# A third buffer pair for the split halves of the factor layer, with ScalarE rounding three halves ahead

## The chip, the cores and the metric

The kernel runs on one core of a Trainium2 chip. The metric is the device time of one execution in microseconds (us), taken as the median of several runs. PE is TensorE, ACT is ScalarE, DVE is VectorE, POOL is GpSimd, SP is SyncE, which here issues all transfers.

## The reference

Two layers with residuals, over x of 16 x 512 x 512 (float32). The first one makes its rank-8 factors from a conditioning vector through a small network; the second is a recurrence over 512 steps in time.

```python
c = layernorm(cond) * ln_gamma + ln_beta            # 16 x 512
h = gelu(c @ W1 + bias1)                            # 16 x 512
w = h @ W2 + bias2                                  # W2: 512 x 16384 (32 MB)
a1, b1, a2, b2 = split(w, 4)                        # each 16 x 512 x 8
mid = gelu(x @ base_down + (x @ a2) @ b2.T)
x = x + x + mid @ base_up.T + (mid @ b1) @ a1.T
next_h = tanh(x[:, t] @ Wx + b + h @ Wh)            # 512 steps
x = x + hs
```

The weights W2 go only into a product of 16 rows; what they cost is their 32 MB of transfer and their preparation.

## The kernel before

The program has three parts, one after the other. First comes the factor layer (the product h @ W2), then chunk -1 (the dense products of the first 32 time steps, with the preparation of the recurrent weights), then 16 chunks of 32 recurrent steps in which the dense products of the next chunk lie beside the recurrence. The change touches the first part alone.

**The factor layer** takes W2 in 32 *halves* of 512 columns (HALVES = 32), each a transfer of 1 MB into one of four slots of the ring `work` (RING = 4). Two halves make one factor tile. For precision each half is held as two numbers, a rounded one (HI) and the rest (LO), in a buffer pair of the tuple `w2_s`. Two such pairs exist, in tiles that are free at this time, `act_s` for even halves and `mid_s` for odd ones. For a half n the steps are:

- SP, `load_w2(n)`, line 337: the transfer into slot n % 4. From half 4 on it waits until the LO part of half n - 4 is written, as that is the last read of the slot. SP issues in program order; ahead of half 4 stands the load of base_up, ahead of half 6 that of base_down, and between half 27 and half 28 the 16 loads of x (line 288).
- ACT, `w2_high(n)`, line 432: the rounding of the half into HI (I call it high n). It waits for the transfer, for the HI matmuls of half n - 2 (`row_hi`) and for the LO part of half n - 2 (`w2_lo`).
- DVE, `w2_low(n)`, line 606: the subtraction that makes LO (low n). It waits for high n and for all matmuls of half n - 2.
- PE, line 823: four matmuls on HI and four on LO, into a bank of `bulk` that alternates between two.
- ACT, line 464: the copy of the bank into `wrow` (copy n), for which PE waits before it uses the bank again for half n + 2.

After two halves PE transposes the row (`spread`, line 812), DVE sums and adds the bias (`factor`, lines 623 and 630), for some tiles PE turns the result (line 800), ACT rounds it (`factor_high`, line 451) and DVE subtracts (`split_factor`, line 637).

Every engine takes its instructions in the order in which they are written. ACT's loop at step n is: high n + 2; at steps 5 to 8 a part of base_up (line 458); at odd n from 5 on, `factor_high` of tile n // 2 - 2; then copy n. DVE's loop at step n is: low n; at steps 5 to 8 a part of base_up (line 613); at even n `factor` of tile n // 2 - 2, at odd n `split_factor` of the same tile. So at an odd step DVE's subtraction on a factor stands ahead of low n + 1, and waits for a rounding that stands behind high n + 2 on ACT.

The tile `wx_s` gets the weights Wx only in chunk -1 (line 503).

Of the kernel before, what the change touches and what calls it, by code (L numbers as in the profile page):

```python
# [25 lines left out]
HI, LO = 0, 1  # L26
# [61 lines left out]
def build(nc: bass.Bass, x, cond, down, up, gamma, beta, w1, bias1, w2, bias2, wx, wh, b, y):  # L88
# [10 lines left out]
    HALVES = 2 * 4 * KT  # L99
    assert COLS == 512 and GB * RANK * REPS == P and NC % 2 == 0 and KT == 4 and TC == 32  # L100

    with ExitStack() as ctx:
        def sb(name, shape, dt=F32):
            return ctx.enter_context(nc.sbuf_tensor(name, shape, dt))
# [4 lines left out]
        def sem(name):  # L109
            return ctx.enter_context(nc.semaphore(name))  # L110
# [4 lines left out]
        wx_s = sb("wx_s", [P, 2, KT, D], F32R)  # L115
# [9 lines left out]
        RING = 4  # L125
        work = sb("work", [P, RING + 2, KT * 512])
# [8 lines left out]
        act_s = sb("act_s", [P, 2, KT, COLS], F32R)  # L135
        mid_s = sb("mid_s", [P, 2, KT, COLS], F32R)
# [22 lines left out]
        w_scale, fwd, inv = scl[:, 0:1], scl[:, 1:2], scl[:, 2:3]  # L159
        bs = sb("bs", [P, KT])  # L160

        w2_s = (act_s, mid_s)
        w1_f = work[:, RING, :].rearrange("p (k n) -> p k n", k=KT)

        wrow = work[0:2 * B, 5, :].rearrange("b (s n) -> b s n", s=2)
# [50 lines left out]
        w2_hi = sem("w2_hi")  # L216
        w2_lo = sem("w2_lo")
        row_hi = sem("row_hi")
        row_mm = sem("row_mm")
# [74 lines left out]
        def plan(rank, first, shares):  # L294
            items = dense_items(KT, rank)
            parts = portions([1 if p >= 0 else 0.5 for _, _, p in items], shares)
            ends = {max(i for i, it in enumerate(items) if it[0] == m): m for m in range(KT)}
            starts = {min(i for i, it in enumerate(items) if it[0] == m): m for m in range(KT)}
            at = {m: first + next(n for n, (a, z) in enumerate(parts) if a <= i < z) for i, m in ends.items()}
            by_slot = {first + n: range(*part) for n, part in enumerate(parts)}  # L300
            return items, by_slot, starts, ends, at
# [119 lines left out]
        def _(act):  # L421
# [4 lines left out]
            def w2_high(n):  # L426

                act.wait_ge(w2_in[n % RING], 16 * (n // RING + 1))
                if n >= 2:
                    act.wait_ge(row_hi, n - 1)  # L430
                    act.wait_ge(w2_lo, n - 1)
                nc.scalar.copy(w2_s[n % 2][:, HI].rearrange("p k n -> p (k n)"), work[:, n % RING, :]).then_inc(w2_hi, 1)  # L432

            w2_high(0)

            act.wait_ge(hT_mm, 1)
            act.wait_ge(vT_done, 1)
            for m in range(KT):
                h1 = bulk[:, 1, m * B:(m + 1) * B]
                nc.scalar.activation(hT[:, m, :], h1, ACT.Gelu, bias=vT[:, 2, m:m + 1])  # L440
                last = nc.scalar.activation(h_s[:, m, HI, :], h1, ACT.Gelu, bias=vT[:, 2, m:m + 1])
            last.then_inc(hT_done, 1)
            w2_high(1)

            def factor_high(n):

                act.wait_ge(fac_done, n + 1)
                src, dst = factor_views(n)
                if W2_TILES[n][0] in (0, 3):
                    act.wait_ge(fac_tr, turned_count(n))  # L450
                nc.scalar.copy(dst[:, HI], src).then_inc(fac_hi, 1)

            for n in range(HALVES):
                if n + 2 < HALVES:
                    w2_high(n + 2)
                if RING < n <= RING + KT:
                    act.wait_ge(up_tr, n - RING)
                    nc.scalar.copy(up_s[:, HI, n - RING - 1], bulk[:, 4 + (n - RING - 1) % 2, :]).then_inc(up_hi, 1)
                if n >= 5 and n % 2:
                    factor_high(n // 2 - 2)  # L460
                act.wait_ge(row_mm, n + 1)
                if n >= 4:
                    act.wait_ge(fac_mm, n // 2 - 1)
                nc.scalar.copy(wrow[:, n // 2 % 2, n % 2 * 512:n % 2 * 512 + 512],
                               bulk[0:2 * B, 2 + n % 2, :]).then_inc(row_done, 1)
                if n == RING + 2:
                    act.wait_ge(stage_in[0], 16)
                    nc.scalar.copy(down_s[:, HI], stage[:, 0]).then_inc(w_hi, 1)
# [78 lines left out]
        def _(dve):  # L547
# [52 lines left out]
            def w2_low(n):  # L600

                dve.wait_ge(w2_hi, n + 1)
                if n >= 2:
                    dve.wait_ge(row_mm, n - 1)
                dst = w2_s[n % 2].rearrange("p s k n -> p s (k n)")
                nc.vector.tensor_tensor(dst[:, LO], work[:, n % RING, :], dst[:, HI].bitcast(F32),  # L606
                                        ALU.subtract).then_inc(w2_lo, 1)

# [24 lines left out]
            def split_factor(n):  # L633
# [3 lines left out]
                nc.vector.tensor_tensor(dst[:, LO], src, dst[:, HI].bitcast(F32), ALU.subtract).then_inc(fac_split, 1)  # L637

            w2_low(0)
            dve.wait_ge(hT_done, 1)  # L640
            nc.vector.tensor_tensor(h_s[:, :, LO, :], hT[:], h_s[:, :, HI, :].bitcast(F32),
# [124 lines left out]
        def _(pe):  # L766
# [12 lines left out]
            for m in range(KT):  # L779
                for k in range(KT):  # L780
                    last = nc.tensor.matmul(bulk[:, 1, m * B:(m + 1) * B], w1_f[:, k, m * P:(m + 1) * P], cT[:, k, :],
                                            start=(k == 0), stop=(k == KT - 1))
            last.then_inc(hT_mm, 1)

            def turn_up(k):

                if k == 0:
                    pe.wait_ge(stage_in[1], 16)
                if k >= 2:
                    pe.wait_ge(up_split, k - 1)  # L790
                for n in range(KT):
                    last = nc.tensor.transpose(bulk[:, 4 + k % 2, n * P:(n + 1) * P],
                                               stage[:, 1, n, k * P:(k + 1) * P], ident[:])
                last.then_inc(up_tr, 1)

            def turn(n):

                pe.wait_ge(fac_done, n + 1)
                for g in range(GROUPS):
                    last = nc.tensor.transpose(turned(n)[:, g * P:(g + 1) * P],  # L800
                                               fac[:, n % 2, g].rearrange("p e b r -> p (e b r)"), ident[:])
                last.then_inc(fac_tr, 1)

            def spread(n):


                pe.wait_ge(row_done, 2 * n + 2)
                if n >= 2:
                    pe.wait_ge(fac_split, n - 1)
                wv = wrow[:, n % 2, :].rearrange("b (d r) -> b d r", r=RANK)  # L810
                for r in range(RANK):
                    last = nc.tensor.transpose(rec[:, n % 2, r * 2 * B:(r + 1) * 2 * B], wv[:, :, r],
                                               ident[0:2 * B, 0:2 * B])
                last.then_inc(fac_mm, 1)

            pe.wait_ge(h_split, 1)
            for n in range(HALVES):
                for part, ready, done in ((HI, w2_hi, row_hi), (LO, w2_lo, row_mm)):
                    pe.wait_ge(ready, n + 1)
                    if part == HI and n >= 2:  # L820
                        pe.wait_ge(row_done, n - 1)
                    for k in range(KT):
                        last = nc.tensor.matmul(bulk[0:2 * B, 2 + n % 2, :], h_s[:, k].rearrange("p s b -> p (s b)"),  # L823
                                                w2_s[n % 2][:, part, k, :], start=(part == HI and k == 0),
                                                stop=(part == LO and k == KT - 1))
                    last.then_inc(done, 1)
                if n >= 3 and n % 2:
                    spread(n // 2 - 1)
                if n >= 4 and n % 2 == 0 and W2_TILES[n // 2 - 2][0] in (0, 3):
                    turn(n // 2 - 2)  # L830
                if RING <= n < RING + KT:
                    turn_up(n - RING)
# [12 lines left out]
            def dense(stage_plan, i, banks, w_s, src, rank_f, done):  # L845

                items, _, starts, ends, _ = stage_plan
                m, k, p = items[i]
                if p >= 0:
                    a, w = PASSES[p]  # L850
                    mm = nc.tensor.matmul(bulk[:, banks[m], :], w_s[:, w, k, m * P:(m + 1) * P], src[:, a, k, :],  # L851
                                          start=(i in starts), stop=(i in ends), skip_group_check=True)
                else:
                    mm = nc.tensor.matmul(bulk[:, banks[m], k * GC:(k + 1) * GC],  # L854
                                          rank_f[:, -1 - p, k, m * P:(m + 1) * P], rank_s[:, k * GC:(k + 1) * GC],
                                          start=False, stop=(i in ends), skip_group_check=True)
                if i in ends:
                    mm.then_inc(done, 1)
# [18 lines left out]
            def chunk(c, par, recur=True, bulk_on=True, y_on=True):  # L877
# [3 lines left out]
                for t in range(TC):  # L881
# [41 lines left out]
                    for i in MID[1].get(t, ()):  # L923
                        m, _, p = MID[0][i]
                        if p == -1 and m == 0:
                            pe.wait_ge(rank_done, 2 * nxt + 1)
                        dense(MID, i, BANK_MID, down_s, act_s, b2_s, mid_mm)
# [48 lines left out]
```

## Time and profile before

| | us |
|---|---|
| median of 3 runs | 1421.26 |
| lowest and highest run | 1417.79, 1422.94 |
| the profiled execution, its own time | 1420.18 |
| its span in the profile | 1418.2 |
| outside its span | 2.0 |
| PE busy | 1320.6 (93%) |
| DVE busy | 971.4 (68%) |
| ACT busy | 690.9 (49%) |

A profile describes one execution. Each row of a timeline gives the start of an instruction or a group of like ones, its duration, the engine, the line, what it writes and reads, and in brackets how long the engine stood idle before it and what released it. Rows marked SPq are the issue of transfers. The factor layer lasts to about 165 us, where low 31 ends.

### The profile page before, as it was taken

How to read it: one execution, taken by the hardware profiler on the slowest of the kernel's cores; microseconds unless marked ns; L12 is line 12 of the kernel's file. 1: busy time of each engine (PE TensorE's matmuls, PEld its weight loads, DVE VectorE, ACT ScalarE, POOL GpSimd, SP SyncE). 2: the span in 40 equal slices, each digit the busy share in tenths (PEclk: the TensorE clock that was granted, in tenths of full speed). 3: DMA queues.
4: the chain of work that ended last, by engine and by line, in shares of the span. 5: the costliest groups of instructions: out<-in, count | busy, mean ns of one | idle time of the engine just before them, and what ended most of it. 6: DMA issues, size and time to landing. Idle time of an engine off the chain costs nothing.

```text
span 1418.2 us, 49800 instructions
## 1 busy us (share of the span) xinstructions
PE 1320.6 (93%) x20524; PEld 1069.6 (75%) x20524; DVE 971.4 (68%) x3757; ACT 690.9 (49%) x2483; POOL 241.0 (17%) x525
## 2 busy tenths in 40 slices
PE   6677799999999999999999999999999999999996
PEld 3333488878887888787888888787888788878864
DVE  5577665777677767776767777777767776767564
ACT  4565435454545544545445454545454545454442
POOL 0100011121121112121212121212111121212111
PEclk9787799999999999999999999999999999999998
DMA  9577601030211111211112120202121212101011
GB/s 320 186 240 206 204 5 29 4 51 11 41 23 32 32 32 32 33 32 32 32 30 34 20 45 9 48 10 47 17 37 27 32 32 32 32 2 32 3 32 31
DMA packets 292273, 75.66 MB, mean 53 GB/s; under 512 B 273072, under 2 KB 273088, under 8 KB 292048
## 3 DMA queue, kind: packets, MB, share of 16 engines
q1 hardware_dynamic: 292048, 72.49, 23.1%
q8 instruction: 162, 2.65, 0.9%
q14 instruction: 63, 0.52, 0.2%
HBM read 55.68 MB, written 16.78 MB: 51 GB/s over the span
## 4 chain that ended last, share of the span: by engine, by line
PE 79%; DVE 8%; ACT 5%; issue 3%; DMA 3%; SPq 0%; DVEq 0%; ACTq 0%; POOLq 0%; POOL 0%
PE bulk L851 40%; PE rec L872 27%; PE bulk L840 7%; PE bulk L854 4%; DMA work<-in_L_cond_W_dram 3%; ACT hf L485 2%; DVE act_s L606 2%; DVE act_s L691 2%; PE bulk L823 2%; DVE z L665 1%; DVE mid_s L606 1%; ACT rec L472 1%; ACT act_s L494 1%; DVE hs L673 1%; DVE hs L670 0%
## 5 line engine op out<-in xcount | busy, mean ns | idle before, releaser
L872 PEld LDWEIGHTS rec<-hs,wh_s 128*128 128x128 f16 x16352 | 444.9, 96 | 141.1 <-DVE hs L673 111.0
L485 ACT ACTIVATE hf<-z,scl 128x32 f32<-128x32 f32 x1024 | 273.4, 314 | 556.2 <-DVE z L665 552.0
L872 PE MATMUL rec<-hs,wh_s 128*128 128x32 f16 x16352 | 497.5, 177 | 22.9 <-ACT rec L472 17.9
L665 DVE TENSOR_REDUCE z<-rec 128x32 f32<-128x96 f32 x1024 | 230.3, 256 | 195.5 <-PE rec L872 186.4
L415 POOL TENSOR_TENSOR work<-work,hf 128x64 f32<-128x64 f32 x352 | 156.3, 444 | 691.6 <-DVE hs L673 691.6
L670 DVE TENSOR_SCALAR hs<-hf 128x32 f16<-128x32 f32 x1024 | 181.9, 178 | 100.6 <-ACT hf L485 100.5
L673 DVE SCALAR_TENSOR_TENSOR hs<-hf,hs 128x32 f16<-128x32 f32 x1024 | 197.0, 192 | 35.3
L851 PE MATMUL bulk<-act_s,down_s 128*128 128x512 f32 x768 | 217.9, 407 | 0.0
L851 PE MATMUL bulk<-mid_s,up_s 128*128 128x512 f32 x768 | 215.6, 407 | 0.0
L851 PE MATMUL bulk<-act_s,wx_s 128*128 128x512 f32 x768 | 203.4, 404 | 0.0
L472 ACT ACTIVATE rec<-work 128x32 f32<-128x32 f32 x1008 | 181.6, 210 | 0.0
L851 PEld LDWEIGHTS bulk<-act_s,wx_s 128*128 128x128 f32 x768 | 136.0, 188 | 24.2
L851 PEld LDWEIGHTS bulk<-mid_s,up_s 128*128 128x128 f32 x768 | 132.7, 188 | 19.0
L851 PEld LDWEIGHTS bulk<-act_s,down_s 128*128 128x128 f32 x768 | 131.7, 188 | 17.8
L415 POOL TENSOR_TENSOR stage<-stage,hf 128x64 f32<-128x64 f32 x160 | 72.4, 453 | 303.9 <-DVE hs L673 303.9
L840 PE MATMUL bulk<-act_s,a_s 128*128 128x256 f32 x384 | 74.6, 342 | 7.1 <-DVE act_s L691 7.1
L823 PE MATMUL bulk<-act_s,h_s 128*32 128x512 f32 x128 | 47.6, 511 | 33.0 <-DVE act_s L606 25.3
L840 PEld LDWEIGHTS bulk<-act_s,a_s 128*128 128x128 f32 x384 | 61.6, 234 | 9.7 <-issue 8.3
L823 PEld LDWEIGHTS bulk<-act_s,h_s 128*32 128x32 f32 x128 | 14.3, 130 | 55.9 <-DVE act_s L606 34.8
L432 ACT CAST act_s<-work 128x2048 fp32r<-128x2048 f32 x16 | 30.4, 1903 | 51.8 <-DVE act_s L606 27.0
L823 PE MATMUL bulk<-mid_s,h_s 128*32 128x512 f32 x128 | 43.5, 485 | 11.5 <-DVE mid_s L606 11.5
L840 PE MATMUL bulk<-mid_s,b_s 128*128 128x256 f32 x384 | 53.3, 289 | 0.0
(126 smaller groups left out, 1088.4 us busy)
## 6 DMA issues: line engine op xcount, KB each, us to landing
work<-in_L_cond_W_dram SPq DMA_DIRECT2D x33, 1024.0 KB, 5.6
work<-in_x_dram SPq DMA_DIRECT2D x256, 64.0 KB, 3.6
out_dram<-work SPq DMA_DIRECT2D x256, 64.0 KB, 2.3
stage<-in_L_cond_base_up_dram SPq DMA_DIRECT2D x1, 1024.0 KB, 17.4
stage<-in_L_cond_base_down_dram SPq DMA_DIRECT2D x1, 1024.0 KB, 11.8
stage<-in_L_cond_Wx_dram SPq DMA_DIRECT2D x1, 1024.0 KB, 14.4
stage<-in_L_cond_Wh_dram SPq DMA_DIRECT2D x1, 1024.0 KB, 13.9
bias2T<-in_L_cond_bias_dram SPq DMA_DIRECT2D x4, 16.0 KB, 3.6
```

What stands on the lines that cost most here:

```text
L415: nc.gpsimd.tensor_tensor(xs, xs, hf[:, t % 4], ALU.add).then_inc(sum_done, 1)
L472: nc.scalar.activation(R[f][:, :, PARTS, :], xw[:, par].rearrange("p k (b t) -> p k b t", t=TC)[:, f * HT:(f + 1) * HT, :, t], ACT.Copy).t ...
L485: nc.scalar.activation(hf[:, t % 4, half], z[:, half], ACT.Tanh, scale=inv).then_inc(tanh_done, 1)
L606: nc.vector.tensor_tensor(dst[:, LO], work[:, n % RING, :], dst[:, HI].bitcast(F32), ALU.subtract).then_inc(w2_lo, 1)
L665: nc.vector.tensor_reduce(z[:, f * HT:(f + 1) * HT], R[f].rearrange("p m j b -> p m b j"), AX.X, ALU.add).then_inc(z_done, 1)
L670: nc.vector.tensor_scalar(hs[:, half, 0, :], hf[:, t % 4, half], H_SCALE, None, ALU.mult).then_inc(hi_done, 1)
L673: nc.vector.scalar_tensor_tensor(out=hs[:, half, 1, :], in0=hf[:, t % 4, half], scalar=H_SCALE, in1=hs[:, half, 0, :], op0=ALU.mult, op1=A ...
L823: last = nc.tensor.matmul(bulk[0:2 * B, 2 + n % 2, :], h_s[:, k].rearrange("p s b -> p (s b)"), w2_s[n % 2][:, part, k, :], start=(part == ...
L840: last = nc.tensor.matmul(bulk[:, out_bank, g * GC:(g + 1) * GC], fac_s[:, w, k, g, :], src[:, a, k, g * GC:(g + 1) * GC], start=(k == g = ...
L851: mm = nc.tensor.matmul(bulk[:, banks[m], :], w_s[:, w, k, m * P:(m + 1) * P], src[:, a, k, :], start=(i in starts), stop=(i in ends), ski ...
L854: mm = nc.tensor.matmul(bulk[:, banks[m], k * GC:(k + 1) * GC], rank_f[:, -1 - p, k, m * P:(m + 1) * P], rank_s[:, k * GC:(k + 1) * GC], s ...
L872: last = nc.tensor.matmul(R[fo][:, m, 0:PARTS, :], wh_s[:, q, k, n * P:(n + 1) * P], hs[:, k, :, :], start=(m == k == q == 0), stop=(k == ...
```

## The change

The tuple `w2_s` gets a third pair, the tile `wx_s`. Half n now uses pair n % 3. ACT makes high 1 and high 2 ahead of its loop, and at step n of the loop it makes high n + 3 instead of high n + 2. The waits for reuse of a buffer are moved to half n - 3 on ACT and on DVE. The ring of four slots, the waits of the transfers, PE's and DVE's order and all that follows half 31 stay.

```diff
-        w2_s = (act_s, mid_s)
+        w2_s = (act_s, mid_s, wx_s)
...
             def w2_high(n):
 
                 act.wait_ge(w2_in[n % RING], 16 * (n // RING + 1))
-                if n >= 2:
-                    act.wait_ge(row_hi, n - 1)
-                    act.wait_ge(w2_lo, n - 1)
-                nc.scalar.copy(w2_s[n % 2][:, HI].rearrange("p k n -> p (k n)"), work[:, n % RING, :]).then_inc(w2_hi, 1)
+                if n >= 3:
+                    act.wait_ge(row_hi, n - 2)
+                    act.wait_ge(w2_lo, n - 2)
+                nc.scalar.copy(w2_s[n % 3][:, HI].rearrange("p k n -> p (k n)"), work[:, n % RING, :]).then_inc(w2_hi, 1)
...
             last.then_inc(hT_done, 1)
             w2_high(1)
+            w2_high(2)
...
             for n in range(HALVES):
-                if n + 2 < HALVES:
-                    w2_high(n + 2)
+                if n + 3 < HALVES:
+                    w2_high(n + 3)
...
             def w2_low(n):
 
                 dve.wait_ge(w2_hi, n + 1)
-                if n >= 2:
-                    dve.wait_ge(row_mm, n - 1)
-                dst = w2_s[n % 2].rearrange("p s k n -> p s (k n)")
+                if n >= 3:
+                    dve.wait_ge(row_mm, n - 2)
+                dst = w2_s[n % 3].rearrange("p s k n -> p s (k n)")
...
-                                                w2_s[n % 2][:, part, k, :], start=(part == HI and k == 0),
+                                                w2_s[n % 3][:, part, k, :], start=(part == HI and k == 0),
```

What ACT does at the start of its loop, before the change (high 1, then step 0 to step 3; w2_in0 to w2_in3 are the transfers into the four slots, row_mm the matmuls of a half, the copies of line 464 into `work` are copy n):

```order
L432 CAST mid_s<-work 128x2048 [waits w2_in1]
L432 CAST act_s<-work 128x2048 [waits w2_lo,row_hi,w2_in2]
L464 COPY work<-bulk 32x512 [waits row_mm]
L432 CAST mid_s<-work 128x2048 [waits w2_lo,row_hi,w2_in3]
L464 COPY work<-bulk 32x512 [waits row_mm]
L432 CAST act_s<-work 128x2048 [waits w2_lo,row_hi,w2_in0]
L464 COPY work<-bulk 32x512 [waits row_mm]
```

The same place on ACT after the change (its line numbers are one higher from here on):

```order
L432 CAST mid_s<-work 128x2048 [waits w2_in1]
L432 CAST wx_s<-work 128x2048 [waits w2_in2]
L432 CAST act_s<-work 128x2048 [waits w2_lo,row_hi,w2_in3]
L465 COPY work<-bulk 32x512 [waits row_mm]
L432 CAST mid_s<-work 128x2048 [waits w2_lo,row_hi,w2_in0]
L465 COPY work<-bulk 32x512 [waits row_mm]
L432 CAST wx_s<-work 128x2048 [waits w2_lo,row_hi,w2_in1]
```

High 2 has no wait for a buffer any more, copy 0 now stands behind the rounding from slot 3 instead of slot 2, and copy 1 behind the rounding from slot 0 (half 4), which is the first slot to be filled a second time.

What ACT does at the end of its loop, before the change (high 28 of step 26 from slot 0, step 27, 28 and 29, then steps 30 and 31; the rounding of line 451 is `factor_high`):

```order
L432 CAST act_s<-work 128x2048 [waits w2_lo,row_hi,w2_in0]
L464 COPY work<-bulk 32x512 [waits fac_mm,row_mm]
L432 CAST mid_s<-work 128x2048 [waits w2_lo,row_hi,w2_in1]
L451 CAST b_s<-fac 128x256 [waits fac_done]
L464 COPY work<-bulk 32x512 [waits fac_mm,row_mm]
L432 CAST act_s<-work 128x2048 [waits w2_lo,row_hi,w2_in2]
L464 COPY work<-bulk 32x512 [waits fac_mm,row_mm]
L432 CAST mid_s<-work 128x2048 [waits w2_lo,row_hi,w2_in3]
L451 CAST a_s<-rec 128x2x128 [waits fac_tr,fac_done]
```

The same place on ACT after the change (high 28 of step 25 first):

```order
L432 CAST mid_s<-work 128x2048 [waits w2_lo,row_hi,w2_in0]
L452 CAST b_s<-fac 128x256 [waits fac_done]
L465 COPY work<-bulk 32x512 [waits fac_mm,row_mm]
L432 CAST wx_s<-work 128x2048 [waits w2_lo,row_hi,w2_in1]
L465 COPY work<-bulk 32x512 [waits fac_mm,row_mm]
L432 CAST act_s<-work 128x2048 [waits w2_lo,row_hi,w2_in2]
L452 CAST b_s<-fac 128x256 [waits fac_done]
L465 COPY work<-bulk 32x512 [waits fac_mm,row_mm]
L432 CAST mid_s<-work 128x2048 [waits w2_lo,row_hi,w2_in3]
L465 COPY work<-bulk 32x512 [waits fac_mm,row_mm]
L452 CAST a_s<-rec 128x2x128 [waits fac_tr,fac_done]
```

The rounding ahead of which a `factor_high` stands waiting is now that of an even half (slots 0 and 2) instead of an odd one, and the `factor_high` of step 29 has no rounding of a half in its own step ahead of it any more.

## Rows read from the trace of the kernel before

**Rows 1.** Busy time by engine in two stretches; granted PE clock, DMA share, GB/s last

```profile
100.00:120.00 20.00, 15.04 (x65) 7.46 (x64) 12.76 (x18) 12.62 (x13) 0.00 (x0) 0.89 0.80 254
...
400.00:1400.00 1000.00, 975.26 (x16710) 817.22 (x16709) 703.17 (x2988) 491.69 (x1988) 191.25 (x431) 0.98 0.17 28
```

**Rows 2.** Waits in the stretch 66 to 125 us: total, times, longest

```profile
DVE b_s L637 <- ACT b_s L451: 12.7, 5, 3.0
...
DVE a_s L637 <- ACT a_s L451: 5.0, 2, 2.6
```

**Rows 3.** Timeline of the stretch 84 to 95 us, steps 14 to 16

```profile
85.14 2.28 DVE L606 TENSOR_TENSOR act_s<-work,act_s 128x2048 fp32r<-128x2048 f32 x1
...
87.45 3.71 SPq L337 DMA_DIRECT2D work<-in_L_cond_W_dram  x2
...
87.53 1.90 ACT L432 CAST act_s<-work 128x2048 fp32r<-128x2048 f32 x1 [2.30 <-DVE act_s L606]
...
88.49 2.28 DVE L606 TENSOR_TENSOR mid_s<-work,mid_s 128x2048 fp32r<-128x2048 f32 x1
...
91.60 1.90 ACT L432 CAST mid_s<-work 128x2048 fp32r<-128x2048 f32 x1 [1.60 <-PE bulk L823]
...
93.81 0.42 DVE L637 TENSOR_TENSOR b_s<-rec,b_s 128x256 fp32r<-128x256 f32 x1 [3.04 <-ACT b_s L451]
94.15 2.28 DVE L606 TENSOR_TENSOR act_s<-work,act_s 128x2048 fp32r<-128x2048 f32 x1
```

**Rows 4.** Transfers issued from 66 to 125 us; the last figure is us from issue to landing

```profile
work<-in_L_cond_W_dram SPq DMA_DIRECT2D x13, 1024.0 KB, 5.5
```

**Rows 5.** The same for single loads, issued from 53 to 60 us and from 82 to 84 us

```profile
work<-in_L_cond_W_dram SPq DMA_DIRECT2D x1, 1024.0 KB, 5.3
...
work<-in_L_cond_W_dram SPq DMA_DIRECT2D x1, 1024.0 KB, 6.2
```

**Rows 6.** The load of half 8, issued when low 4 ended (window 30 to 35 us)

```profile
work<-in_L_cond_W_dram SPq DMA_DIRECT2D x1, 1024.0 KB, 9.1
```

**Rows 7.** Timeline from 31 to 46 us: low 4, high 7, low 6

```profile
31.09 2.29 DVE L606 TENSOR_TENSOR act_s<-work,act_s 128x2048 fp32r<-128x2048 f32 x1 [2.68 <-ACT act_s L432]
...
39.87 1.90 ACT L432 CAST mid_s<-work 128x2048 fp32r<-128x2048 f32 x1 [0.23 <-DMA work<-in_L_cond_W_dram]
...
43.23 2.28 DVE L606 TENSOR_TENSOR act_s<-work,act_s 128x2048 fp32r<-128x2048 f32 x1
```

**Rows 8.** DVE from 68 to 131 us: low 10, low 12, low 24

```profile
68.23 2.29 DVE L606 TENSOR_TENSOR act_s<-work,act_s 128x2048 fp32r<-128x2048 f32 x1
...
76.85 2.28 DVE L606 TENSOR_TENSOR act_s<-work,act_s 128x2048 fp32r<-128x2048 f32 x1
...
128.08 2.28 DVE L606 TENSOR_TENSOR act_s<-work,act_s 128x2048 fp32r<-128x2048 f32 x1
```

**Rows 9.** The end of the layer on DVE: low 23, 26, 27 and 28, split_factor 12, low 31

```profile
122.80 2.30 DVE L606 TENSOR_TENSOR mid_s<-work,mid_s 128x2048 fp32r<-128x2048 f32 x1
...
136.41 2.28 DVE L606 TENSOR_TENSOR act_s<-work,act_s 128x2048 fp32r<-128x2048 f32 x1
...
139.75 2.28 DVE L606 TENSOR_TENSOR mid_s<-work,mid_s 128x2048 fp32r<-128x2048 f32 x1
...
151.30 2.28 DVE L606 TENSOR_TENSOR act_s<-work,act_s 128x2048 fp32r<-128x2048 f32 x1
...
159.44 0.42 DVE L637 TENSOR_TENSOR a_s<-rec,a_s 128x256 fp32r<-128x256 f32 x1 [2.52 <-ACT a_s L451]
...
163.12 2.29 DVE L606 TENSOR_TENSOR mid_s<-work,mid_s 128x2048 fp32r<-128x2048 f32 x1
```

**Rows 10.** SP's issues around the loads of x

```profile
125.54 12.69 SPq L288 DMA_DIRECT2D work<-in_x_dram  x16
138.27 4.16 SPq L337 DMA_DIRECT2D work<-in_L_cond_W_dram  x4
```

**Rows 11.** ACT at step 26, high 28

```profile
146.00 1.90 ACT L432 CAST act_s<-work 128x2048 fp32r<-128x2048 f32 x1 [9.49 <-DMA work<-in_L_cond_W_dram]
```

## The prediction

> **What bounds the kernel now.** I read the busy time by stretch first. Over the long third part PE is busy 975.26 of 1000 us [rows 1]; the change issues nothing there, so I leave it as it is. In the factor layer no engine is full: of 20 us PE is busy 15.04, DVE 12.76, ACT 12.62, and the transfers run at 254 GB/s [rows 1]. So waits set the pace, and the timeline must say which.
>
> The timeline of one pair of halves shows it [rows 3]. Low 14 ends at 85.14 + 2.28 = 87.42. DVE does `factor` and then low 15 from 88.49, which ends at 90.77. ACT's high 17 waits for low 15 and for PE's HI matmuls of half 15, and starts at 91.60. Behind it stands `factor_high`, and DVE's subtraction on the factor, released by that, starts only at 93.81 after an idle time of 3.04. Low 16 stands behind it and starts at 94.15. So each pair costs two subtractions and the `factor` work on DVE, then a rounding of 1.90 on ACT during which DVE stands still. The waits say the same in total: 12.7 + 5.0 us in 7 pairs, 2.5 us each [rows 2]. From low 12 at 76.85 to low 26 at 136.41 there are 7 such pairs, so one takes 8.51 us [rows 8, 9].
>
> Are the transfers a second limit? A load takes 5.5 us from issue to landing [rows 4], and load n is issued when low n - 4 ends: SP's issue at 87.45 is 0.03 behind the end of low 14 [rows 3]. This is the load of half 18. At present its rounding, high 18, is made at step 16, some 9 us later. The load has landed at 87.45 + 5.5 = 92.95 and nobody waits.
>
> **The change, part by part.**
>
> *What it leaves.* At step n ACT now makes high n + 3, and the wait for reuse is on low n and the HI matmuls of half n: the same two events at the same step as before. DVE's order is the same too. So the lead of a third buffer is spent on ACT's program order, and the stall of 2.5 us per pair stays: at an odd step `factor_high` still stands behind a rounding that can't start before low n has ended. I cost the gain in the steady part at nothing. No instruction is added or removed, only names of buffers change.
>
> *What it adds.* The ring still has four slots. High n + 3 needs load n + 3, issued when low n - 1 ends, so it is wanted one step after its issue. At an odd step, where low n - 1 is an even half, low n ends 90.77 - 87.42 = 3.35 us after low n - 1 [rows 3], but the load lands 5.5 us after its issue [rows 4]. ACT waits there for the transfer, and with it `factor_high`, DVE's split, and low n + 1. PE's HI matmuls, which held high 17 until 91.60, are ready before the load is (87.45 + 5.5 = 92.95), so the two waits don't add up. A pair then takes 2.28 (low even) + 0.03 + 5.5 (landing) + 2.55 (from the start of the rounding to the next even low: 91.60 to 94.15 [rows 3]) = 10.36 us. Even steps have more time: there high n + 3 is wanted some 7.7 us after its issue.
>
> A rule can be set beside this row. The Trainium skill, DMA: Bandwidth & Descriptors, section Anatomy of one DMA, fits a transfer as about 2.0 us fixed plus its bytes at 436 GB/s (for the GpSimd path); as an estimate that is 4.4 us for 1 MB, and each stalled pair would be 1.1 us shorter, so that the whole would end about 9 us below my sum. The same page's Rules for kernel authors say to issue a DMA early and to wait for it late; this change waits for it a step earlier. The row of this kernel, 5.5 us over 13 loads, decides.
>
> *The start.* Loads 4 to 8 come at the rate of the transfers. Load 8 was issued when low 4 ended, 31.09 + 2.29 = 33.38 [rows 7], and landed 9.1 us later, at 42.5 [rows 6]. Step 5 made high 7 at 39.87, and low 6 began 3.36 us later at 43.23 [rows 7]. Now step 5 makes high 8, which can't start before 42.5. Low 6 comes 42.5 - 39.87 = 2.6 us later. To step 9 there are parts of base_up in the loop and the gap between even and odd lows is wide enough for a landing, so the 2.6 is only carried on: low 10 from 68.23 [rows 8] to 70.85.
>
> *The steady part.* Low 10 ends at 73.15, load 14 lands 0.03 + 5.5 later, and low 12 follows 2.55 behind that: 81.2 instead of 76.85 [rows 8]. Six more pairs of 10.36 bring low 24 to 143.4 instead of 128.08 [rows 8], 15.3 late.
>
> *Around the loads of x.* Low 22 is at 81.2 + 5 x 10.36 = 133.0; an even low and the odd one behind it take 139.75 + 2.28 - 136.41 = 5.62 [rows 9], so low 23 ends at 138.6. In the profile that was 122.80 + 2.30 = 125.10 [rows 9]: load 27, and the x loads behind it, are issued 13.5 later. SP needs 12.69 us to issue the x loads, and load 28 waits behind them [rows 10]. It was issued at 138.27, and high 28 began at 146.00 [rows 10, 11]. Both move by 13.5: high 28 at 159.5. Until now high 28 was in step 26 and held up only low 28; lows 26 and 27 (136.41, 139.75 [rows 9]) ran meanwhile. Now it is in step 25, with `factor_high` behind it, and low 26 has to wait: 159.5 + 2.55 = 162.05. This step is the second price.
>
> *The end.* Low 26 ends at 164.35, load 30 waits for it and lands at 169.9. High 30 is in step 27, low 28 follows at 172.45. Low 29 ends 5.62 later, at 178.05. Here is the gain: step 29 has no rounding of a half left, so `factor_high` is ready and DVE's idle time of 2.52 us [rows 9] is gone. Low 30 begins 0.03 + 0.34 (93.81 to 94.15 [rows 3]) later at 178.4, and low 31 ends at 184.05. It was 163.12 + 2.29 = 165.41 [rows 9].
>
> **Sum:** 184.05 - 165.41 = 18.65 us. It is made of 2.6 at the start, 7 stalled pairs of 1.8 to 1.85 on the mean pair (12.8), 6 for high 28 standing ahead of two lows with the late loads behind it, and 2.5 given back at the end. All that follows hangs on low 31 and moves as a whole. On the profiled execution's 1420.18 that gives 1438.8; the median of the runs is 1.1 higher, which gives 1439.9. I say 1440.
>
> **Bounds.** The landing is the one uncertain size. The single loads run from 5.3 to 6.2 us [rows 5]; the 6.2 is one issued 3.4 us behind another and still sharing the engines with it. It counts 8 times (7 pairs and load 30): 5.3 gives 1.6 less, 6.2 gives 5.6 more. PE's waits at a low clock could move the main part by 1 or 2 us either way, and the runs spread over 5 us. The likeliest case's own range is 1433 to 1446.
>
> **The rivals.**
>
> *The transfers are on time after all.* ACT and PE are idle while the load runs, and if it then landed within 3.35 us no pair would stall. What is left is 2.6 at the start, and at the end low 26 at 148.65 + 2.55 = 151.2, load 30 at 153.5 + 3.35, low 28 at 159.4, low 31 done at 171: 5.6 us late, 1427. Against it: no load of the trace is under 5.3 us [rows 5]. 6 in 100.
>
> *The rounding really gets ahead.* If high n + 3 started before low n has ended, DVE's 2.5 us of idle time per pair [rows 2] would vanish. It decides from the point at which `factor_high` is no longer behind a rounding that waits for low n. With some 10 pairs from step 9 on that is 25 us: 1396. For it: the idle time is real and its releaser is that rounding. Against it: the wait in the changed code names low n at step n as before. Another way to the faster side would need the same point. 3 in 100.
>
> *It gets worse than the sum.* With copy n behind a stalled rounding PE could lack its bank for half n + 2, and the HI matmuls of the next odd half, at 1.7 to 1.9 us for four, would hold ACT beyond the landing. PE has 5.5 us for work of about 4.5 us, so this needs about 1 us more for it to show; at 1 to 1.5 us per pair, 8 to 12 us: 1448 to 1452. 8 in 100.
>
> **How the numbers follow.** The likeliest case has 83 in 100. Within 1433 to 1446 I put most of it; to leave no more than 2 in 10 outside, the range given is 1431 to 1447. A measurement of this kernel tells about 0.5%, 7 us, from no change. Slower by more: the likeliest and the worse case, 0.91. Within: the punctual transfers, 0.06. Faster: 0.03.
>
> **What the profile after would show.** At odd steps from 11 on, ACT's idle time before line 432 is released by the transfer, not by DVE, with the rounding 5.5 us behind the end of the even low; even lows are 10.4 us apart between 81 and 143 us; DVE's waits for ACT at line 637 grow to about 4.4 us each. High 28 starts near 159.5, low 31 ends near 184, and from there every event has the same distance to low 31 as before. The prediction is wrong if DVE's waits per pair stay at 2.5 us (then the landing is hidden), if they go to zero (then the order of waits was misread), or if the third part changes its length.

## The result and the profile after

The changed kernel takes 1439.54 us as the median of four runs (1438.29 to 1440.78), the kernel before 1421.04 on the same chips (1417.79 to 1422.94). The ratio is 1.0133 with a 95% interval of 1.0112 to 1.0153: slower by 18.5 us. 1440 was forecast. The profiled execution took 1439.17, 19.0 more than that of before, and its span is 1437.2.

In the rows of the changed kernel line numbers behind the new line of ACT are one higher: 607 is the subtraction of a half, 638 that on a factor, 452 its rounding. The timeline of the same pair, steps 14 to 16, answers to [rows 3] (ACT and DVE in the stretch 92 to 103 us):

```profile
90.71 2.28 DVE L607 TENSOR_TENSOR wx_s<-work,wx_s 128x2048 fp32r<-128x2048 f32 x1
...
93.10 1.90 ACT L432 CAST wx_s<-work 128x2048 fp32r<-128x2048 f32 x1 [2.30 <-DVE wx_s L607]
...
94.06 2.28 DVE L607 TENSOR_TENSOR act_s<-work,act_s 128x2048 fp32r<-128x2048 f32 x1
...
98.48 1.90 ACT L432 CAST act_s<-work 128x2048 fp32r<-128x2048 f32 x1 [3.01 <-DMA work<-in_L_cond_W_dram]
100.29 0.36 ACT L452 CAST b_s<-rec 128x256 fp32r<-128x256 f32 x1
...
100.69 0.42 DVE L638 TENSOR_TENSOR b_s<-rec,b_s 128x256 fp32r<-128x256 f32 x1 [4.35 <-ACT b_s L452]
101.03 2.28 DVE L607 TENSOR_TENSOR mid_s<-work,mid_s 128x2048 fp32r<-128x2048 f32 x1
```

Low 14 starts at 90.71 and ends at 92.99, low 15 ends at 96.34. In the kernel before the rounding of step 15 started 0.8 us behind the end of low 15. Now it is high 18 and starts at 98.48, 2.1 us behind low 15 and 5.49 behind low 14, whose end lets its load be issued; its idle time is ended by the transfer. DVE's subtraction waits 4.35 us instead of 3.04, and low 16 comes at 101.03. The waits of the stretch 66 to 125 us, total, times and longest, answer to [rows 2]:

```profile
DVE b_s L638 <- ACT b_s L452: 17.5, 4, 4.5
...
ACT mid_s L432 <- DMA work<-in_L_cond_W_dram: 8.7, 3, 3.1
...
DVE a_s L638 <- ACT a_s L452: 6.7, 2, 4.4
...
ACT wx_s L432 <- DMA work<-in_L_cond_W_dram: 5.6, 2, 3.0
...
ACT act_s L432 <- DMA work<-in_L_cond_W_dram: 3.0, 1, 3.0
```

Six waits of DVE now take 24.2 us, 4.0 each (the first, of step 9, is still a short one), where seven took 17.7. ACT's waits for transfers are new. The transfers themselves are as fast as in [rows 4] (issues from 66 to 125 us; the last figure is the median in us from issue to landing):

```profile
work<-in_L_cond_W_dram SPq DMA_DIRECT2D x12, 1024.0 KB, 5.4
```

The lows (DVE's subtractions) that the sum was made of, as DVE's timeline has them (low 6, 10, 12, 24, then 26, 28, split_factor 12, low 30, the sum for the next factor, low 31), answer to [rows 7 to 9]:

```profile
45.04 2.29 DVE L607 TENSOR_TENSOR act_s<-work,act_s 128x2048 fp32r<-128x2048 f32 x1
...
70.04 2.28 DVE L607 TENSOR_TENSOR mid_s<-work,mid_s 128x2048 fp32r<-128x2048 f32 x1
...
80.39 2.28 DVE L607 TENSOR_TENSOR act_s<-work,act_s 128x2048 fp32r<-128x2048 f32 x1
...
142.16 2.29 DVE L607 TENSOR_TENSOR act_s<-work,act_s 128x2048 fp32r<-128x2048 f32 x1
...
160.87 2.28 DVE L607 TENSOR_TENSOR wx_s<-work,wx_s 128x2048 fp32r<-128x2048 f32 x1
...
171.12 2.28 DVE L607 TENSOR_TENSOR mid_s<-work,mid_s 128x2048 fp32r<-128x2048 f32 x1
...
176.67 0.42 DVE L638 TENSOR_TENSOR a_s<-rec,a_s 128x256 fp32r<-128x256 f32 x1
177.00 2.28 DVE L607 TENSOR_TENSOR act_s<-work,act_s 128x2048 fp32r<-128x2048 f32 x1
180.10 0.42 DVE L624 TENSOR_REDUCE fsum<-rec 128x128 f32<-128x256 f32 x1 [0.82 <-PE rec L813]
...
181.25 2.29 DVE L607 TENSOR_TENSOR mid_s<-work,mid_s 128x2048 fp32r<-128x2048 f32 x1
```

The layer ends at 183.54 instead of 165.41. Around the x loads SP and ACT answer to [rows 10, 11], first SP:

```profile
137.94 12.92 SPq L288 DMA_DIRECT2D work<-in_x_dram  x16
150.91 15.98 SPq L337 DMA_DIRECT2D work<-in_L_cond_W_dram  x4
```

and ACT at step 25, high 28:

```profile
158.29 1.90 ACT L432 CAST mid_s<-work 128x2048 fp32r<-128x2048 f32 x1 [11.36 <-DMA work<-in_L_cond_W_dram]
```

and DVE behind it, ahead of low 26:

```profile
160.52 0.43 DVE L638 TENSOR_TENSOR b_s<-fac,b_s 128x256 fp32r<-128x256 f32 x1 [12.73 <-ACT b_s L452]
```

The four loads 28 to 31, issued within 4.16 us before, now take 15.98 us to be issued, since loads 30 and 31 wait for lows that stand behind high 28. The recurrent part is the same within 0.1%: in the stretch 400 to 1400 us PE is as busy as in [rows 1] (PE, PE load, DVE, ACT, POOL, then clock and DMA):

```profile
400.00:1400.00 1000.00, 976.82 (x16683) 820.37 (x16679) 707.04 (x2987) 493.56 (x1987) 191.45 (x429) 0.98 0.17 29
```

### The profile page after: what moved, and what is told of

Its sections match the earlier page's. It is cut to its first block, busy times and chain, and to the rows that moved or that the text cites. A ratio compares the mean times of both kernels' runs of the same rounds, so it can differ in the third digit from the quotient of the medians.

```text
span 1437.2 us, 49798 instructions
## 1 busy us (share of the span) xinstructions
PE 1324.1 (92%) x20524; PEld 1073.0 (75%) x20524; DVE 971.9 (68%) x3757; ACT 690.6 (48%) x2483; POOL 240.5 (17%) x525
## 4 chain that ended last, share of the span: by engine, by line
PE 78%; DVE 8%; DMA 5%; ACT 5%; issue 3%; SPq 1%; DVEq 0%; POOLq 0%; POOL 0%; ACTq 0%
PE bulk L852 39%; PE rec L873 27%; PE bulk L841 7%; DMA work<-in_L_cond_W_dram 5%; PE bulk L855 4%; ACT hf L486 2%; DVE act_s L692 1%; DVE z L666 1%; DVE mid_s L607 1%; ACT rec L473 1%; SPq L288 1%; DVE act_s L607 1%; DVE wx_s L607 1%; ACT act_s L495 1%; DVE hs L674 0%
## 5 line engine op out<-in xcount | busy, mean ns | idle before, releaser
L852 PEld LDWEIGHTS bulk<-mid_s,up_s 128*128 128x128 f32 x768 | 132.9, 188 | 18.9
L852 PEld LDWEIGHTS bulk<-act_s,down_s 128*128 128x128 f32 x768 | 131.8, 188 | 17.7
L824 PE MATMUL bulk<-act_s,h_s 128*32 128x512 f32 x88 | 32.1, 515 | 24.5 <-DVE act_s L607 19.1
L523 ACT ACTIVATE work<-bulk,bs,scl 128x512 f32<-128x512 f32 x48 | 37.0, 773 | 29.8 <-PE bulk L852 29.8
L751 DVE TENSOR_TENSOR mid_s<-gel,mid_s 128x512 fp32r<-128x512 f32 x64 | 45.5, 712 | 7.6 <-ACT mid_s L514 7.6
L824 PE MATMUL bulk<-wx_s,h_s 128*32 128x512 f32 x80 | 28.6, 507 | 22.8 <-DVE wx_s L607 21.3
## 6 DMA issues: line engine op xcount, KB each, us to landing
stage<-in_L_cond_base_up_dram SPq DMA_DIRECT2D x1, 1024.0 KB, 16.6
```

Source lines behind the costliest of these rows:

```text
L751: nc.vector.tensor_tensor(mid_s[:, LO, m], gel[:, m % 2], mid_s[:, HI, m].bitcast(F32), ALU.subtract).then_inc(mid_done, 1)
```

## Experiments

Each kernel was run beside the kernel before on the same chip. The median of that was 1421.21 for four of them (the third pair with the old lead, the later transfers, and the two with the factor's rounding first) and 1420.64 for the other four.

### The third pair with ScalarE's old lead

```diff
             w2_high(1)
-            w2_high(2)
...
-                if n + 3 < HALVES:
-                    w2_high(n + 3)
+                if n + 2 < HALVES:
+                    w2_high(n + 2)
```

> The changed kernel with ScalarE's order put back: three buffer pairs, but high n + 2 at step n, as before. Theory (the loss comes from asking for the transfer one step earlier, and the gain from a third pair was lost because the rounding still waited for low n at step n): high n + 2 now waits only for low n - 1 and its matmuls, and load n + 2 has landed long before, so the loss goes. ACT is held by copy n - 1, whose LO matmuls begin when low n - 1 ends and take 1.1 to 1.9 us with 0.5 of copy behind, so the rounding starts about 1 us before low n ends instead of 0.1 to 0.8 behind it. DVE's idle time per pair falls from 2.5 to about 1.3 us, a pair takes 7.0 to 7.5 us, and the kernel ends 12 to 18 us below the kernel before (1403 to 1409). Rival 1 (the third tile itself is the burden: its place, or a third buffer changes PE or DVE times): stays near 1439. Rival 2 (the pair time of 8.5 us is set by PE or the transfers and not by the order on ACT): near 1421.

Measured: 1405.24 us, ratio 0.9894 (0.9875 to 0.9913), 16.0 below the kernel before. Its waits in the stretch 66 to 125 us:

```profile
DVE b_s L637 <- ACT b_s L451: 8.2, 7, 2.1
```

The idle time per pair is 1.2 us instead of 2.5. So the third tile is no burden. With two buffers the rounding of half n + 2 had to wait for low n; with three and the same lead it waits for low n - 1. At step 21 the rounding of half 23 now starts 1.5 us before low 21 ends (timeline, ACT and DVE):

```profile
99.53 2.28 DVE L606 TENSOR_TENSOR act_s<-work,act_s 128x2048 fp32r<-128x2048 f32 x1
...
100.31 1.90 ACT L432 CAST wx_s<-work 128x2048 fp32r<-128x2048 f32 x1
```

The layer ends at 148.00 instead of 165.41. Of these 17.4 us, 7.9 are won ahead of low 10 (some 2 us of scatter at the start included), where ACT's parts of base_up stand behind the rounding in the same way, and 11.3 from low 10 to low 26; some 3 are lost again at the loads of x. The whole loss of the change, and the loss of this gain, come from the lead of three.

### Two pairs, each transfer issued one half later

```diff
                 if n >= RING:
-                    sp.wait_ge(w2_lo, n - RING + 1)
+                    sp.wait_ge(w2_lo, n - RING + 2)
```

> The kernel before with one number changed: load n waits for low n - 3 instead of low n - 4, so that each transfer is issued one half later; two buffer pairs and high n + 2 at step n as before. Theory: this makes the same distance between issue and need as the change did, so at odd steps from 11 on ACT waits for the transfer, even lows are 10.3 to 10.4 us apart, DVE's idle time ahead of line 637 is 4.3 to 4.4 us per pair, and the kernel ends 17 to 21 us above the kernel before (1438 to 1442). Rival (the third tile or ACT's order made the loss): within 3 us of 1421.

Measured: 1443.84 us, ratio 1.0160 (1.0138 to 1.0181), 22.6 above; the profiled execution took 1440.14. The size is 1.8 us above the upper bound that was expected. DVE and ACT from step 13 to low 16 (timeline, 86 to 102 us; the second row of line 606 is low 16, the first low 14):

```profile
88.44 1.90 ACT L432 CAST mid_s<-work 128x2048 fp32r<-128x2048 f32 x1 [2.91 <-DMA work<-in_L_cond_W_dram]
...
90.64 0.42 DVE L637 TENSOR_TENSOR b_s<-rec,b_s 128x256 fp32r<-128x256 f32 x1 [4.34 <-ACT b_s L451]
90.98 2.28 DVE L606 TENSOR_TENSOR act_s<-work,act_s 128x2048 fp32r<-128x2048 f32 x1
...
101.03 0.42 DVE L637 TENSOR_TENSOR b_s<-rec,b_s 128x256 fp32r<-128x256 f32 x1 [4.41 <-ACT b_s L451]
101.36 2.28 DVE L606 TENSOR_TENSOR act_s<-work,act_s 128x2048 fp32r<-128x2048 f32 x1
```

Even lows 10.38 us apart and idle times of 4.34 and 4.41, with nothing changed but the time of issue: the same picture as the changed kernel's. The distance between issue and need is the cause. One thing differs: step 29 still has a rounding of a half here, so nothing is given back at the end (low 30 comes 10.52 us behind low 28, in the changed kernel 5.88), and the layer ends at 186.79, 21.4 us later than in the kernel before.

### The changed kernel with half the bytes in a load

```diff
-                sp.dma_start(work[:, n % RING, :].rearrange("p (k n) -> p k n", k=KT),
-                             w2_v[:, :, c0:c0 + 512]).then_inc(w2_in[n % RING], 16)
+                sp.dma_start(work[:, n % RING, :].rearrange("p (k n) -> p k n", k=KT)[:, 0:HT],
+                             w2_v[:, 0:HT, c0:c0 + 512]).then_inc(w2_in[n % RING], 16)
...
+            nc.gpsimd.memset(work[:, 0:RING, HT * 512:], 0.0).then_inc(pool_set, 1)
...
+            act.wait_ge(pool_set, 8)
             w2_high(0)
```

> The changed kernel, but each load of a half brings only the first 256 rows of W2 (512 KB instead of 1 MB); the rest of each slot is set to zero once by GpSimd, so half of the product h @ W2 is left out. The instructions on PE, ACT and DVE keep their number and size. It measures the term of the sum: pair = landing + 4.86 us. The loads come 2.7 us apart where the queue is full (high 2 to high 5 of the changed kernel), so half the bytes should land 1.35 us earlier, at 4.1 to 4.2 us after issue. Theory: even lows come 9.0 us apart instead of 10.35, DVE idles 3.0 us per pair at line 638 instead of 4.35, and the kernel is 17 to 27 us below the changed one (12 to 17 us of it in the start and around high 28). Rival (the pair time isn't set by the landing): even lows stay 10.3 us apart.

One execution, with half of the product h @ W2 left out: 1415.84 us, 23.3 below the changed kernel's profiled execution. The issues from 66 to 100 us:

```profile
work<-in_L_cond_W_dram SPq DMA_DIRECT2D x8, 512.0 KB, 3.7
```

and its DVE at low 12, at low 14, ahead of low 16, and at low 24 (line 610 is the subtraction of a half, 641 that on a factor):

```profile
73.21 2.28 DVE L610 TENSOR_TENSOR act_s<-work,act_s 128x2048 fp32r<-128x2048 f32 x1
...
81.37 0.42 DVE L641 TENSOR_TENSOR b_s<-rec,b_s 128x256 fp32r<-128x256 f32 x1 [2.52 <-ACT b_s L455]
81.71 2.28 DVE L610 TENSOR_TENSOR wx_s<-work,wx_s 128x2048 fp32r<-128x2048 f32 x1
...
90.08 0.42 DVE L641 TENSOR_TENSOR b_s<-rec,b_s 128x256 fp32r<-128x256 f32 x1 [2.74 <-ACT b_s L455]
...
124.68 2.29 DVE L610 TENSOR_TENSOR act_s<-work,act_s 128x2048 fp32r<-128x2048 f32 x1
```

The load lands 1.7 us earlier, more than the 1.35 expected, and low 14 comes 8.50 us behind low 12; from low 12 to low 24 a pair takes 8.58 on the mean. By the formula that is 3.7 + 4.86 = 8.56. In one of the seven odd steps from 11 to 23 the rounding is held by PE instead of the transfer, as in [rows 3]; so a still earlier landing would soon bring nothing, and it is near that point that the pair has about the kernel before's own length of 8.51. The landing is the term: with the work on PE, ACT and DVE kept, 1.7 us less of it made the mean pair 1.7 us shorter (8.58 instead of 10.30).

### The changed kernel with x behind the last load

```diff
-            sp.wait_ge(hT_mm, 1)
-            for k in range(KT):
-                dma_x(sp, 0, k)
             for n in range(HALVES - RING, HALVES):
                 load_w2(n)
+            sp.wait_ge(hT_mm, 1)
+            for k in range(KT):
+                dma_x(sp, 0, k)
```

> The changed kernel with the 16 loads of x issued behind load 31 instead of ahead of load 28. It takes out the part of the loss that load 28 has. Theory: load 28 is issued when low 24 ends (144.4 in the changed kernel's profile) and lands 5.5 us later, so high 28 starts near 149.9 instead of 158.29 and low 26 near 152.5 instead of 160.87; x has landed by the time low 31 ends. 8 us below the changed kernel, 1430 to 1433, still 9 to 12 us above the kernel before, as 7 stalled pairs remain and one more is added. Rival (the x loads only change places with another wait: x is late at the end of the layer): within 3 us of the changed kernel.

Measured: 1430.47 us, ratio to the kernel before 1.0068 (1.0053 to 1.0083), 9.1 below the changed kernel. DVE's timeline at split_factor 10, ahead of low 26, and at the first turning of x:

```profile
151.11 0.43 DVE L638 TENSOR_TENSOR b_s<-fac,b_s 128x256 fp32r<-128x256 f32 x1 [4.21 <-ACT b_s L452]
...
173.40 2.51 DVE L657 STREAM_TRANSPOSE work<-work 128x512 f32<-128x512 f32 x4
```

The idle time of 12.73 us that the changed kernel had here (at 160.52) is an ordinary one of 4.21, and x has landed when it is wanted. The remaining 9.8 us aren't the price of the stalled pairs by itself, as the kernel before has its own idle time of 9.49 us ahead of high 28 [rows 11] and wasn't run without it.

### The factor's rounding first, with three pairs and with two

The same move in the changed kernel (lead three, shown) and in the kernel before (lead two). It puts `factor_high`, and at steps 5 to 8 the parts of base_up, ahead of the rounding of a half:

```diff
             for n in range(HALVES):
-                if n + 3 < HALVES:
-                    w2_high(n + 3)
                 if RING < n <= RING + KT:
                     act.wait_ge(up_tr, n - RING)
...
                 if n >= 5 and n % 2:
                     factor_high(n // 2 - 2)
+                if n + 3 < HALVES:
+                    w2_high(n + 3)
                 act.wait_ge(row_mm, n + 1)
```

> The changed kernel with one move on ScalarE: at step n the parts of base_up and factor_high stand ahead of the rounding of half n + 3 instead of behind it. Theory: the late transfer was paid only because DVE's split waited behind the rounding. It now finds factor_high done, low n + 1 follows low n after 0.4 us, and the 5.5 us of landing lie beside two lows. A pair takes 6.0 us of DVE work, or 6.4 to 7.2 where PE's spread at the low clock comes last; from step 9 to 25 that is 1.3 to 2.5 us less per pair than the kernel before, with up to 8 us more from the x loads, where low 26 and 27 no longer wait for load 28. 15 to 28 us below the kernel before (1393 to 1406). Rival (ScalarE's wait for the transfer still reaches DVE or PE through copy n, which stays behind it): only the 4.4 us turn into another wait, and the kernel stays between 1421 and 1440.

Measured: 1404.60 us, ratio 0.9884 (0.9860 to 0.9908), 16.6 below.

> The kernel before with the same move on ScalarE (parts of base_up and factor_high ahead of the rounding of half n + 2), two pairs. Theory (DVE's 2.5 us of idle time per pair is this order alone, and a third pair isn't needed to take it away): DVE's idle time at line 637 nearly vanishes, a pair takes 6.2 to 7.2 us, and the kernel ends 13 to 24 us below the kernel before (1397 to 1408); copies come earlier than with high n + 3, the step that waits for load 28 is one later. Rival (with two pairs a rounding that starts when low n ends, 1.9 us long, now holds low n + 2 instead): the idle time moves to line 606, and the kernel stays within 5 us of 1421.

Measured: 1396.20 us, ratio 0.9828 (0.9805 to 0.9850), 25.0 below, 1 us more than expected. The waits of the latter in the stretch 66 to 125 us, then two rows of its DVE:

```profile
DVE b_s L637 <- ACT b_s L451: 3.4, 4, 1.7
```

```profile
57.41 2.28 DVE L606 TENSOR_TENSOR act_s<-work,act_s 128x2048 fp32r<-128x2048 f32 x1
...
108.40 2.29 DVE L606 TENSOR_TENSOR act_s<-work,act_s 128x2048 fp32r<-128x2048 f32 x1
```

The last two rows are low 10 and low 26: eight pairs in 50.99 us, 6.4 each instead of 8.5. So nearly all of the 2.5 us of DVE's idle time per pair is ACT's order, and can be had with two pairs. But the 25 us aren't this alone. Low 10 comes 10.8 us earlier than in the kernel before; that is the part of the move that concerns base_up, and some 2 us of scatter between executions at the start (low 4 lies at 28.64 here and at 30.69 in the last run below, whose instructions are the same up to there). From low 10 to low 26 another 17.2 are won, and some 5 are lost behind low 26, at the loads of x, before the end of the layer brings 2.3 back.

With three and the lead of three the late transfer still finds a way; ACT at steps 18 and 19 and DVE behind it (timeline, 91 to 98 us):

```profile
94.83 1.90 ACT L432 CAST act_s<-work 128x2048 fp32r<-128x2048 f32 x1 [0.96 <-DMA work<-in_L_cond_W_dram]
...
96.63 0.57 ACT L465 COPY work<-bulk 32x512 f32<-32x512 f32 x1
...
97.11 0.36 ACT L452 CAST b_s<-rec 128x256 fp32r<-128x256 f32 x1
...
97.50 0.42 DVE L638 TENSOR_TENSOR b_s<-rec,b_s 128x256 fp32r<-128x256 f32 x1 [2.03 <-ACT b_s L452]
```

Now that pairs are short, the rounding of an even step waits for its transfer too, and the next `factor_high` stands behind it and the copy. That costs 2.03 us here, and these are the waits from 66 to 125 us:

```profile
DVE b_s L638 <- ACT b_s L452: 8.1, 6, 2.1
...
DVE a_s L638 <- ACT a_s L452: 2.4, 1, 2.4
```

Together 10.5 us, 7.1 more than with two pairs. The medians lie 8.4 apart, and so do the ends of the layer (148.87 and 140.35, 8.5). That is a sum and not this wait alone: low 10 is already 3.8 us later (61.18), the pairs to low 26 take 7.4 more, and 2.6 are gained behind low 26, at the loads of x. The rival was right that ACT's wait for the transfer still reaches DVE, but it comes through the rounding's place ahead of the next `factor_high` more than through the copy, and it is far smaller than the rival had it.

### Both moves together, and the best of them

Third pair, old lead and `factor_high` first, in one kernel:

> Third pair, high n + 2 at step n, and the parts of base_up and factor_high ahead of it. Of the two moves each gave 16 and 25 us alone. Theory: two pairs with factor_high first already leave DVE 0.5 us of idle time per pair, and a pair at 6.5 us with the transfers busy 99% of the time; the third pair lets the rounding start before low n ends but the transfer isn't there sooner. So within 3 us of two pairs with factor_high first (1393 to 1399). Rival (the gains add up): 1385 or less.

Measured: 1394.78 us, ratio 0.9821 (0.9806 to 0.9835). The gains don't add up: with the factor's rounding first, a third pair brings 1.4 us, which the runs don't tell from nothing.

Two pairs, `factor_high` first, and x behind load 31:

> Two pairs, high n + 2, factor_high first, and the loads of x behind load 31. In the profile of two pairs with factor_high first, high 28 stood idle for 13.35 us and low 28 came 16.8 us after low 27. Theory: that gap shrinks to about 4 us, but x then is issued from about 115 to 128 us and lands by about 131, where low 31 would end near 126, so DVE waits some 4 to 5 us for it: 6 to 9 us below two pairs with factor_high first (1387 to 1391). Rival (x late costs all that was won): near 1396.

Measured: 1388.12 us, ratio 0.9774 (0.9758 to 0.9791). It is 32.5 below the kernel before and 51 below the changed one. The end of the layer on DVE, the turning of x:

```profile
128.38 1.89 DVE L656 STREAM_TRANSPOSE work<-work 128x512 f32<-128x512 f32 x3
...
132.33 0.71 DVE L656 STREAM_TRANSPOSE work<-work 128x512 f32<-128x512 f32 x1 [2.07 <-DMA work<-in_x_dram]
```

x is 2.07 us late for its last quarter, less than the 4 to 5 expected.

## Why the prediction was right

**No gain in the steady part.** Right in its cause: at odd steps ACT's rounding waits for what it waited for, and the third pair with the old lead shows what it would have been worth (16 us) had the lead been left alone.

**The stalled pairs.** Forecast 10.36 us a pair. The profile has (142.16 - 80.39) / 6 = 10.30: loads land after 5.4 us, not 5.5. The estimate by the Trainium skill's fit (DMA: Bandwidth & Descriptors, Anatomy of one DMA), 4.4 us for 1 MB, put the sum about 9 us lower; this case's traces don't agree with it, with 5.4 and 5.5.

**The start.** Low 6 came 45.04 - 43.23 = 1.8 us late, not 2.6. High 8 started 0.8 us before the 42.5 of the forecast:

```profile
41.68 1.91 ACT L432 CAST wx_s<-work 128x2048 fp32r<-128x2048 f32 x1 [0.19 <-DMA work<-in_L_cond_W_dram]
```

Low 4 was 0.8 us earlier in this execution than in the one before's (30.27 against 31.09), and the load of half 8 hangs on it. The step is right and its size off by that. Executions differ by more than this at the start: low 4 lies at 29.29 in the run with x behind load 31, whose instructions are the same up to there.

**Around the x loads.** High 28 at 158.29 (forecast 159.5), low 26 at 160.87 (162.05): 1.2 us early, carried from the terms above. With x behind load 31 low 26 comes 8.5 us sooner after low 24 (10.2 us instead of 18.7), so the price of high 28 standing ahead of two lows comes from the x loads.

**The end.** The wait at the last but one factor is gone, as forecast: split_factor 12 begins at 176.67 with no idle time. But low 31 follows low 30 by 4.25 us and not by 3.34, since DVE now waits 0.82 us for PE's `spread`. The sum had put this wait at nothing, and gave no reason: PE's spread stands behind the LO matmuls of half 29, which start only when low 29 ends, at 176.75. It starts at 179.00.

**The sum.** 183.54 - 165.41 = 18.1 us at the end of the layer, forecast 18.65 (the parts that the prediction lists add up to 18.9, as 12.8 and 6 stand there for 12.7 and 5.85). From there to the end of the execution it is 0.9 us more than before. That lies in the recurrent part, 1199.92 us from DVE's first reduction into `z` on (at 237.28) against 1198.86 (from 219.34), and can't be told from scatter: in the traces of all ten kernels this part takes 1198.86 to 1201.02. Together 19.0. The small misses, 0.8 and 0.4 too high and 0.9 and 0.9 too low, cancel. That is luck: the total is closer than its terms are, though each of them would have stayed well inside the range.

**The rivals.** Transfers on time: this needed 3.35 us, and no full load from 45 to 125 us landed under 5.2 us in either trace. (One did in 5.2 in the kernel before, at 113 us, so the prediction's "under 5.3" is slightly off.) The half loads at 3.7 come nearest to it. The rounding getting ahead of low n: it takes the old lead, or another order on ACT, as the experiments show. PE holding the rounding beyond the landing: not seen with full loads.

**The bounds.** The prediction puts the load of 6.2 us down to one issued 3.4 us ahead of it. That isn't shown: every second load of this stretch stands 3.35 us behind another, and all but one of these took 5.4 to 5.5 in the kernel before. Why single ones took 6.2 (there) and 6.4 (in the changed kernel, at 96 us) stays open.

## What to carry to other kernels

A further buffer pays only through the wait that it moves: keep the order and the lead, and the wait for the old buffer falls one step back; raise the lead with it, and the wait is where it was, while every input is asked for one step sooner from a ring that didn't grow. Look at what stands behind a waiting instruction on its own engine: here moving small roundings (the factor's and those of base_up) ahead of the large one was worth 25 us with no further buffer. Where a long run of transfer issues stands ahead of a load that is wanted soon, give it another place.

## What the runs showed of the hardware

A load of 1 MB landed 5.4 us after its issue and one of 512 KB 3.7 us after, both as medians, so 1.7 us is what the second 512 KB cost and some 2 us would be left at no bytes, an estimate from these two. That remainder is the size that the Trainium skill's page DMA: Bandwidth & Descriptors, Anatomy of one DMA, states as the fixed cost; the bytes are dearer here (1.7 us for 512 KB, where its fit gives 1.2 as an estimate). The loads of x, 64 KB each, held SP for 12.92 / 16 = 0.81 us apiece here. That isn't a fixed price: the next 16 such loads of the same execution took 0.61 each.

```profile
184.51 9.71 SPq L288 DMA_DIRECT2D work<-in_x_dram  x16
```
